# Four-quadrant score products in the first tile of a local attention, and new turns for all engines

## The diff under test

The first tile's scores were 64 x 128 products, one for each head; they become two 64 x 64 products for each head, on the two halves of the queries, as the second tile's already were. The strings of turns are new on all five engines; two pieces of the code are otherwise the only ones touched.

```diff
                     for j in range(NB):
-                        for i in range(2 if t else 1):
+                        for i in range(2):
+
+                            keys, at = slice(WIN * (i + 1) if t else 0, WIN * (i + 1) + P if t else P), slice(j * P, (j + 1) * P)
                             for a, job in enumerate(jobs):
-                                rows, at = slice(FDH * a, FDH * (a + 1)), slice(j * P, (j + 1) * P)
-                                if t == 0:
-                                    pe.matmul(Lo.tile(job)[:, at], q_t[rows, j, 0:P], k_t[rows, j, 0:P], start=(j == 0), stop=False)
-                                else:
-                                    pe.matmul(Lo.tile(job)[WIN * i:WIN * (i + 1), at], q_t[rows, j, P + WIN * i:P + WIN * (i + 1)],
-                                              k_t[rows, j, WIN * (i + 1):WIN * (i + 1) + P], start=(j == 0), stop=False)
+                                rows = slice(FDH * a, FDH * (a + 1))
+                                pe.matmul(Lo.tile(job)[WIN * i:WIN * (i + 1), at], q_t[rows, j, t * P + WIN * i:t * P + WIN * (i + 1)],
+                                          k_t[rows, j, keys], start=(j == 0), stop=False)
...
 TURNS = {
     "sync": (
-        "ggrgrgrgrgrgrgwsrsrwrwxsxsxsxsxsxsxsxsxsxsxsxsxsxszzzzxxzzzz"),
+        "ggrggrgrgrgrgrwsrsrwrwxsxsxsxsxsxsxsxsxsxsxsxsxsxszzxzzxzzzz"),
...
     "gpsimd": (
-        "connggmmmmmmngmgimrmimmmmmmmmmmggmmrmmmmmmmmmmmmmggmnmmmrmmmmmmmmmmmmmggmpmmmmmmmmrmmmmmmmmggmmmmrmmmmmmmmmmmm"
+        "connggmmmmmmngmgrmmmmmmmmmmiimmggmmrmmmmmmmmmmmmmggmnmmmrmmmmmmmmmmmmmggmpmmmmmrmmmmmmmmmmmggmmmrmmmmmmmmmmmmm"
...
```

More of the change, by code:

```diff
@@ L1886 @@
     "sync": (
-        "ggrgrgrgrgrgrgwsrsrwrwxsxsxsxsxsxsxsxsxsxsxsxsxsxszzzzxxzzzz"),
+        "ggrggrgrgrgrgrwsrsrwrwxsxsxsxsxsxsxsxsxsxsxsxsxsxszzxzzxzzzz"),
     "tensor": (
-        "ggggggggggmmgmgggmmggmmggmmggmmggggggggmmmmgggrgggrmmggrmmmrgggmmgmgrmmgmmgmgmmgmgmmmrggmmmgmgggggggggmmmmgggr"
-        "gggrggmmmrmrgggmmgmrmgmmgmmgmgmmgmgmmmmgrgmmgmgmmgggggmgggmmmmmggggggrggmmmmrrgggmmgmrgmmmgmmgmgmmmgrgmmmgmgmm"
-        "mmgrgmmgggmgmgmmgggmmmmmggggggrggmmmmrgggmmgmrgmmgmmgmgmmmmgrgmmmmggmmgmgmmmgggmgmgmmgggmmmrmmgggrgggrggmmmmrr"
@@ L1892 @@
[L1892 to L1896, removed]
@@ L1897 @@
-        "bxssxbbssasabsaasbxssssxbssxxaxbaxaxassaaasssxbxxsbbxsxxaxsssxsssxxbbxxbxbssaaxssasxbbsabbsaxxsssasbssaxbxxxxs"
-        "sssbsabaasaaasabssssbsbbxsbxbbxssxaxxaaxassbsabxabbxxaxxasbxxsxbassbabaaassasasxxxxxbxbbbbssbbassaasabxbbsabsa"
-        "asabssbsssbbaaaaaaasbsbbbbxbxxbxaxxsasxasxabxxbbbsaxxaxbxxabaxxbxxbxxaxaaaabaabbbbxbxxbxxxxx"),
-    "scalar": (
[L1901 to L1909, removed]
@@ new lines @@
+        "ggggggggggmmgmgggmmggmmggmmggmmggggggggmmmmgggrgggrmmgrgmrmmgggmrmgmgrmgmgmgmmgmgmmmmggmmmmgmgggggggggmmmmgggr"
+        "ggrggrgmmmrgggmmgmgmmgmmgmgmmgmgrmmrgmgmmgmgmmmmggggggmmggmgggmgggmmgrgmrmmrgggmmgmrgmmmgmmgmgmmgmgmmmmgrgmrmg"
+        "mgmmggmggmgmmmgmmggmgggmgggmmgrgmrmmrgggmmgmrgmgmmmmgmgmggmmmmgmgmrgrmmgmmmmggggmgmmmgmmggmgggmgggmmgrgmrmmrgg"
+        "gmmgmrgmmmgmmgmgmmgmgmmmmgrgmrmgmgmmggmggmgmmmgmmggmgggmgggmmgrgmrmmrgggmmgmrgmgmmmmgmgmggmmmmgmgmrgrmmgmmmmgg"
+        "ggmgmmmgmmggmgggmgggmmgrgmrmmrgggmmgmrgmmmgmmgmgmmgmgmmmmgrgmmmgmgmmrmggggggggmmmggsmmssssmmssmmmsssssarsrsrss"
@@ new lines @@
+        "srssmmsmmmmsrsmrmmmasmmmmsammsmmmmammmmammmmammmaxxmasxxxxaxsaaxxssxssxssxbaaxbxbssbaasssxbxxsbxsxxxssssxssxxb"
+        "axxbxaxssxaasssbbbbsabsbbssssxxssxxbxabxbxssbaasssbxxxsbxxsxxssssxssxxbaxxbxaxssxaassasabasbbbsbxxassxssxxssxb"
+        "xbassaasssbbbsxbxsxaassxxxssxssabxxassxbxxssxsxbxsbasaaxxssxssxssxaaxaxssbabbbssbsbxbsxxasxxxxssssxssxxaaxxaxb"
+        "xssxbssbasabsaasxxssxssbssxxbaxaxaassbabassasxxxsbxxsxbxbssssxssxxbbaxxbxbssaassasxbxbsabbsaxxsssasbsasxbxxxxs"
+        "sssbsbaaasaaaabsxbbsbsbssbbasaaxxasxxxbbbsbasssasaxabxbxxxbxxbsaxaaasaxbsasabbsbsbsbbasaaxaxssxxxxssxbsabbsaba"
@@ new lines @@
+        "asbsbsssbxsbaxxaasxxxaasaassxbsbbbbsbbaxaaxabbbxabxsaxxxxabaxbxxxxbxbaxaaaabaabbbbxbbxxxxxxx"),
+    "scalar": (
+        "gggggggggggmmmmmmmmmmmgggggmgggmgmmgggggmmggggmmmgggrmmmmmmmmmmmmmmmmmmggggmgmgggmgmmgggggggggmmmgggmmmmmmmmmm"
+        "mrmmmmmmmmmmgggggmmgggmgggmggmgmmggggmmmgggmmmmmmmmmmmmmmmmrmmmmmggmggmmmgmmmgggmgggmggmgmmggggmmmgggmmmmmmmmm"
+        "mmmmmmmrmmmmmmggggmmmgmmmgggmgggmggmgmmggggmmmgggmmmmmmmmmmmmmmmmrmmmmmggmggmmmgmmmgggmgggmggmgmmggggmmmgggmmm"
+        "mmmmmmmmmmmmmrmmmmmmggggmmmgmmmgggmgggmggmgmmggggmmmgggmmmmmmmmmmmmmmmmrmmmmmmmgggggmgggmgmgsmmsssssmmsssssssm"
+        "mmasssssmssssmsmsmmmmsrsmmmmamsmmmsmmmmmmmammmmmmmmmmammsxxxxxxassxxasasxsssxsssxbaaxbssssbxsxssssssssssxxbaxx"
+        "xaxssssabbsbbbsssssssxxsssxxbxbxssabssxsxssssssssssxxbaxxxaxssaassabsbbbssxxbsasxsssxxsssxassssbbsxassxssbssss"
+        "ssaxssxxxssxxbsassxxassasssxxsssxaaxssbbbbssbxsxssassssssssxxaxxxbxassbsssassxxbsssxsssssxxaxaaassbassxsxbssbb"
+        "sssssszssxxbbaxxxssassaxbsbssbxsxssssasssxxxxssssbasaaaasbsxbbsbssbssassaxsabbssssbaxxxbxsxaxaassaabsssbbsbsbs"
+        "sasaxxssxxxxssabbsabsssssssbxssaxaasaasssbsbbbbaazxbabxsbxxxxsaxxxxxbxazaaaabbbbbxxz"),
@@ L1910 @@
     "gpsimd": (
-        "connggmmmmmmngmgimrmimmmmmmmmmmggmmrmmmmmmmmmmmmmggmnmmmrmmmmmmmmmmmmmggmpmmmmmmmmrmmmmmmmmggmmmmrmmmmmmmmmmmm"
-        "mggmpmmmmmmmmrmmmmmmmmggmmrmmmmmmmmmmmmmiomssssmamsmsmpmmsmsmsmsmmmmmmrmmmobspsxssssxiixassbssssxasbsssssxxass"
-        "ssssbxassssssbxxssssssxasbsssssxaxbssssssxsasssssxbxassssssbxssssssaxxbsssssasbassssbssaxbxsssassbxsazzzbzzzss"
-        "xabxxzzzzzz"),
+        "connggmmmmmmngmgrmmmmmmmmmmiimmggmmrmmmmmmmmmmmmmggmnmmmrmmmmmmmmmmmmmggmpmmmmmrmmmmmmmmmmmggmmmrmmmmmmmmmmmmm"
@@ L1915 @@
+        "mggmpmmmmmrmmmmmmmmmmmggmmmrmmmmmmmmmmmiomssssmamsssssrmsmmmmmpmmmmmmmmmmmoabsxspssssxiixassssssbxssbssssxxass"
+        "ssssbxassssssxbxssssssaxsbsssssxxasbsssssxsasssssxxbsasssssbxssssssaxxbssasssbsabssxssassbxxsasssssbazzzbzszsa"
+        "zxbxxzzzzzz"),
     "vector": (
-        "nnnrgggggmmggmggmmggmggmggmggmmgggggmmnrrnggrrmrrrrrmrgggmggmmggmggmmggmggrmrggmmmmmgggggmmrrggrrrrrrrmmgrggmm"
-        "ggmggmggmmggmmggmggmgmggggmrmrmgmgmmrrnnrrrrmmrrgggmrgmggmgmrggmmggmmggmmggmmgmggggmrmrmgmgmmrrpprrrmmgggmrggr"
@@ L1918 @@
[L1918 to L1922, removed]
@@ L1923 @@
-        "bssxsbbsbaassabbabsaaxbasabaabbssxababbsabsbsbxaasazzbbxxbxazzxzasaabbbabzsaasbsxbbaaabbxbxxazzzbxzxxzxz"),
+        "nnnrgggggmmggmggmmggmggmggmggmmgggggmnmrrngrrgrmrrrrmrgggmggmggmggmmggmmggrmrggmmmmmgggggmmrrgrrgrrrrrmgggmggm"
+        "mggrmggmmggmggmmggmmgggggmngrgrmmmrrmmrrnmmrrrgrggmrggmggmmrggmmggmmggmggmmgmmggggmgrgrmmmrrmmrrpmmrpgrggmrggr"
+        "mggmrgmgmgmgrgmgmmggmmgmmggggmngrgrmmmrrmmrrrmmrrrgggmrggmggmmrggmmggmmggmggmmgmmggggmgrgrmmmrrmmrrpmmrpgrggmr"
+        "ggrmggmrgmgmgmgrgmgmmggmmgmmggggmgrgrmmmrrmmrrrmmrrrgggmrggmggmmrggmmggmmggmmggmgggggmomqqmassssarmrsrrmssrrmr"
@@ L1924 @@
+        "srrmrmsrsmmsrmmsmmpmmpamqmmaaammammaamsrarabassbxsppsqssxbsxbbxbsbaassbxxbsxasxssbbsxbaaasassasbbbsssaxabbsxbb"
+        "xsabassxbxsxbasxssbbsxbsaassassssxbbsxabsxaassabbasbaaxxbsxssxabsabbsaxssbbsbsssxsxaaxsabssbxxbsxsxssaasxaabas"
+        "aassbbaasbasbsbsxbsxbbxsbassxaxsxasxsssbbaabsaaxssabbasabbsabssabsbaxsbxbsbsxasaasbbsabaasasabbaaxbxbxabaxbbsa"
+        "bbssbsxsaaasbsbasbaaxasabxaabbsbasabsxbbasbsbsxsbaaxxazzbbzbaaaxabsabbzasabsxzbsaabbazbbxbxxazzbzzxxzxxz"),
 }
```

## The computation

```python
x = L0_attn_x                                   # (8, 256, 128) float32
xn = _layernorm(x)
x = x + _L0_attn_ref(xn, ...) * _silu(_L0_ffn_ref(xn, ...))      # slot attention; 16 routed experts and a shared one
xn = _layernorm(x)
x = x + _L1_attn_ref(xn, ...) * _silu(_L1_ffn_ref(xn, ...))      # encoder, 4 blocks; local attention, 2 layers

# inside _L1_ffn_ref: 8 heads of 64, windows of 64 tokens; a query sees its own window and the one before
sim = jnp.einsum('bhwid,bhwjd->bhwij', bq, bk)
mask = (i < j) | (i > j + WINDOW) | (j == -1)
sim = jnp.where(mask, -jnp.finfo(sim.dtype).max, sim)
attn = jax.nn.softmax(sim, axis=-1)
out = jnp.einsum('bhwij,bhwjd->bhwid', attn, bv)
```

## Where the time went without the edit

| | |
|---|---|
| median of 3 runs | 1205.49 us (1201.71 to 1216.61) |
| the profiled execution | 1206.74 us, its span 1204.1 us |
| TensorE matmul (PE) busy | 1059.1 us, 88% |
| TensorE weight load (PEld) busy | 777.0 us, 65% |
| VectorE (DVE) busy | 958.6 us, 80% |
| ScalarE (ACT) busy | 692.9 us, 58% |
| GpSimd (POOL) busy | 583.8 us, 48% |
| mean granted clock of TensorE | 0.968 |
| chain that ended last | PE 49%, DVE 26%, ACT 10%, issue 8%, POOL 3% |

### One profiled run, no edit

The page is one execution under the profiler, slowest core; times in us unless marked ns, Lnnn a source line. Parts: engine busy times, 40 slices in busy tenths (PEclk is TensorE's granted clock), DMA queues, the critical chain, the costliest instruction groups (busy, mean ns, idle before and its releaser), DMA issues.

```text
span 1204.1 us, 26796 instructions
## 1 busy us (share of the span) xinstructions
PE 1059.1 (88%) x10016; PEld 777.0 (65%) x10032; DVE 958.6 (80%) x2142; ACT 692.9 (58%) x1724; POOL 583.8 (48%) x542
## 2 busy tenths in 40 slices
PE   4987998989999999698899899889988989997987
PEld 3665776767776777466656666466665655764664
DVE  2767778888878887889987977698796888779885
ACT  4362647474747464465666566556766657556453
POOL 3033232333233332747855667367665568275542
PEclk8998999999999999889989999899999999999999
DMA  5021000010001000100500000000000000000001
GB/s 180 2 65 53 12 2 23 2 24 2 15 2 24 2 15 2 36 15 18 176 6 8 13 12 10 3 12 12 10 12 3 13 12 10 3 11 12 19 22 36
DMA packets 25566, 27.25 MB, mean 23 GB/s; under 512 B 8496, under 2 KB 20288, under 8 KB 25440
## 3 DMA queue, kind: packets, MB, share of 16 engines
q1 hardware_dynamic: 25008, 24.77, 7.3%
q10 hardware_dynamic: 432, 0.79, 0.2%
HBM read 16.11 MB, written 2.10 MB: 15 GB/s over the span
## 4 chain that ended last, share of the span: by engine, by line
PE 49%; DVE 26%; ACT 10%; issue 8%; POOL 3%; another core or an unknown queue 1%; DMA 1%; POOLq 0%; SPq 0%; DVEq 0%; ACTq 0%
PE bank L615 4%; PE bank L1342 4%; PE bank L1314 4%; PE bank L606 4%; PE bank L607 3%; PE bank L1306 3%; PE bank L479 3%; ACT sim L1530 3%; PE bank L565 2%; PE bank L1449 2%; DVE l_sq L1787 2%; DVE norm L1783 1%; DVE l_sq L1793 1%; PE bank L459 1%
## 5 line engine op out<-in xcount | busy, mean ns | idle before, releaser
L832 POOL TENSOR_TENSOR y<-y,part 128x256 f32<-128x256 f32 x128 | 97.5, 762 | 231.2 <-ACT part L746 229.2
L746 ACT ACTIVATE part<-bank,mix 128x128 f32<-128x128 f32 x272 | 85.2, 370 | 89.5 <-PE bank L615 80.9
L1640 POOL TENSOR_TENSOR l_turned<-l_qk,l_rot 128x256 f32<-128x256 f32 x128 | 117.0, 945 | 14.1 <-ACT l_qk L1508 14.1
L1648 POOL TENSOR_TENSOR sim<-sim,sim_rec 128x1024 f32<-128x1024 f32 x32 | 60.6, 1897 | 99.6 <-DVE sim_rec L1824 99.6
L1644 POOL TENSOR_TENSOR rnorm<-norm,half_pow 128x16 f32<-128x16 f32 x32 | 105.9, 3308 | 2.6 <-DVE norm L1784 1.2
L1342 PE MATMUL bank<-l_w,l_h 128*128 128x512 f32 x192 | 93.0, 612 | 5.4 <-ACT l_h L1502 4.2
L615 PE MATMUL bank<-w_down_t,hid 128*128 128x128 f32 x544 | 89.8, 290 | 6.4 <-DVE hid L1013 5.5
L615 PEld LDWEIGHTS bank<-w_down_t,hid 128*128 128x128 f32 x544 | 76.7, 195 | 25.5 <-issue 15.7
L737 ACT ACTIVATE tanh_g<-bank 128x256 f32<-128x256 f32 x136 | 53.0, 389 | 65.4 <-PE bank L607 55.3
L1530 ACT ACTIVATE sim<-sim 128x128 f32<-128x128 f32 x256 | 75.2, 296 | 22.0 <-DVE sim L1818 21.9
L606 PE MATMUL bank<-xn_t,w_in_t 128*128 128x256 f32 x272 | 86.8, 401 | 0.2 <-issue 0.2
(11 more groups left out here) (262 smaller groups left out, 2943.2 us busy)
## 6 DMA issues: line engine op xcount, KB each, us to landing
l_v<-l_v SPq DMA_DIRECT2D x32, 128.0 KB, 2.3
e_w<-L_attn_w SPq DMA_DIRECT2D x4, 768.0 KB, 7.2
w_in_t<-L_ffn_w_in SPq DMA_DIRECT2D x4, 512.0 KB, 5.9
kv_chunks<-kv SPq DMA_DIRECT2D x128, 16.0 KB
l_wm<-L_ffn_w SPq DMA_DIRECT2D x2, 789.0 KB, 8.3
l_w<-L_ffn_w SPq DMA_DIRECT2D x2, 768.0 KB, 9.5
w_down_t<-L_ffn_w_down SPq DMA_DIRECT2D x4, 256.0 KB, 6.4
e_row<-L_attn_row SPq DMA_DIRECT2D x2, 512.0 KB, 5.6
```

The lines of the kernel that those rows point to most:

```text
L746: last = act.activation(part[:, n % 2, t, :], M.tile(job)[:, t * D:(t + 1) * D], ACT.Copy, scale=mix[:, p, t, e:e + 1])
L832: ins = pool.tensor_tensor(y[:, p], y[:, p], part[:, n % 2], ALU.add)
L1640: last = pool.tensor_tensor(turned[:, t, hs, to], qk[:, t, hs, src], by, ALU.mult)
L1648: pool.tensor_tensor(sim[:, t], sim[:, t], sim_rec[:, t].unsqueeze(2).to_broadcast([P, FH, P]), ALU.mult).then_inc(SL["weights"], 1)
```

## On the chip

New time over old: 1.0343, so slower.

The changed kernel took 1249.51 us (median of 4 runs, 1245.06 to 1255.5) against 1207.74 us before: a ratio of 1.0343, 95% interval 1.0261 to 1.0425. It is slower by some 42 us; the forecast was 1192 us.

What follows compares the result with a forecast made beforehand. TensorE, 88% busy and carrying half of the chain of waits, was taken to set the pace of both layers. 1205.5 - 10 (set-up turn) - 3 (score products) = about 1192 us, 80% range 1180 to 1203 us.

Steps and rivals of the forecast that it cites:

- The moved set-up turn: GpSimd's second-layer set-up, moved past 95 us: 8.7 us TensorE wait and 2 us clock won, less 1: about 10 us.
- The new products: First tile's scores as 64 x 64 products: 1.11 for 1.35 us a pass, 3.9 us less TensorE over 16, 3 saved.
- The new order elsewhere: Many small waits outside the two priced places, TensorE idle some 145 us in all: plus or minus 8 us, no lean.
- The way to the other side: Redrawn turns put an engine behind a late piece in several second-layer passes, 1.5 us each: 24 lost against 13 won, 1217 us.

## Afterwards

### Why the prediction was wrong

The forecast was 1192 us, within 1180 to 1203, with a chance of 3% for slower by over 2%. The kernel took 1249.51 us against 1207.74, ratio 1.0343. Below, x1 is the first layer's result for a sequence, and a stretch is the time from one sequence's x1 to the next. Where runs beside different runs of the kernel before are compared, their ratios to it are used, times 1207.74 us.

**The main cause: the DMA queue's turns put the stores of five sequences behind the next chunk copies.** In the first layer SyncE, which issues the DMAs, now issues 16 copies of k and v chunks (11.7 us, 0.73 us each) before the store of a finished sequence and the load that stands behind it. VectorE has pieces in its string that need three of those loads, and stood still three times, 9.1, 8.95 and 9.35 us, with TensorE mostly at half clock afterwards (granted clock 0.62 from 280 to 286 us). With only this change of one letter made in the kernel before, it took 1256.7 us against 1208.67, 48 us more, which is more than the whole loss; with only this one undone in the changed kernel, 1230.89 instead of 1249.51 us, 18.6 less (20.8 by the ratios). The Trainium skill, "DMA: Bandwidth & Descriptors", section "Anatomy of one DMA — SWDGE (gpsimd) path", says that a semaphore wait happens on the issuing sequencer before dispatch, not in the DMA engines; the section describes the DMAs of GpSimd, while these go out from SyncE. The traces agree as far as they show it: the DMA engines were busy for 0.13 of the window from 268 to 274 us, and the store of an x1 begun at 261.94 us went out at 273.34, when its issuer came to it.

**The second cause: the first layer's redrawn compute turns.** With the stores early, these turns cost 19.8 us by the ratios: 1.0171 with them (1230.89 us), 1.0007 with the old ones in the same kernel (1206.29 us; 24.6 us by these medians, which come from two chips). From the 2nd x1 to the 6th a stretch is 63.7 to 66.1 us with them and 60.1 to 61.9 with the old ones. One part is shown: at the handover between sequences TensorE has too few expert products to cover the softmax, idles (3.20 us busy of 6) and then runs at a granted clock of 0.58; with three expert pieces moved there the clock stayed at 1.00, and two stretches that had lost clock were 2.3 and 2.4 us shorter (the whole kernel 4.6 us by the ratios, with intervals that overlap). The Trainium skill, "TensorE: Matmul & The Clock Gate", Part 1, puts it as "the default state is throttled, and activity releases the throttle"; the traces agree: 1.00 (2.4 GHz) with the pause filled, and 0.50 (1.2 GHz) in the two windows from 284.5 to 296.5 us, during TensorE's 14.46 us wait and at its end, when only the stores were late. The rest of the 19.8 us is not split further, and its cause stays open.

In the changed kernel the two weigh about the same. The late stores are called the main cause because alone, with the old compute turns, they cost more than the whole loss. The two do not add up: the new compute turns copy k and v earlier and so shorten the waits for the late loads, from some 14 us to 9, 42.0 us in all to 27.4. That is some 15 us of the 26 by which the late stores cost less beside the new turns (by the ratios 20.8 us against 46.7); the rest of the difference is not explained.

Point by point:

- *The moved set-up turn gives 10 us.* Right. Moved alone it gave 9.5 us (1199.2 against 1208.67 us, ratio 0.9917, interval 0.9891 to 0.9942), and in the changed kernel the first x1 comes 8 us earlier (one execution each).
- *The new products free 3.9 us of TensorE, 3 us of them on the path.* Mis-sized. Alone they gave 1207.26 us, ratio 0.999 (0.9966 to 1.0015). TensorE spent 39.0 us on all score products, against 39.8: 0.8 us less. The forecast compared two means of different clocks, 84 ns for the old form and 35 for the new. The old form's mean had passes at half clock in it (2.08 us for 16 products, against 1.16 at full clock), while the second tile's, from which the new form's price was taken, ran at full clock each time (1.10 us for 32). At full clock the first tile's new group takes 1.10 us too, so that a pass wins 0.06 us and 16 passes 1 us; at half clock it takes 1.99.
- *The new order elsewhere is worth plus or minus 8 us with no lean.* This is the step that failed. By the ratios it was some 53 us to the bad side: 20.8 for the late stores, 19.8 for the first layer's compute turns, and some 12 for the turns from the place on where the two layers mix (1.0007 against 0.9917 for the set-up turn alone, and the 0.001 that the products gave; the traces show 7 us of it in the one mixed stretch). The order of the DMA queue stood in the diff, letter by letter, and the sum priced only the set-up turn of all the new strings; a store moved behind 16 issues could have been priced from the trace of the kernel before, where the issues took 11.7 us each time and VectorE's first piece with the stored tokens began 6.1 us after x1 (258.72 against 252.62 us) without a wait. The largest part was three waits, not noise.
- *The way to the other side was a late piece in several passes of the second layer, 1217 us.* The kind was right and the place wrong: the loss is in the first layer. What follows its last x1 took 637.0 us against 636.4. Where the two layers mix, the stretch is 62.9 us instead of 55.4; that loss stays with the old turns of the first layer (62.2 us) and is not there with the new products alone (54.7 us), so it comes from the turns of the mixed part.

The sum of what was measured, by medians: 1208.7 before; 1199.2 with the set-up turn; 1206.3 with the products and the turns from the mixed part on; 1230.9 with the first layer's compute turns; 1249.5 with the late stores. The third and the last were not taken beside the others, and the kernel before ran at 1205.93 and 1207.74 us beside them; as ratios to it the four are 0.9917, 1.0007, 1.0171 and 1.0343, and these are to be trusted before the medians.

### What to carry to other kernels

Where engines follow a fixed order, read the order of the engine that issues DMAs first, and count its issue time as work: 16 small copies were 11.7 us, and the store and load behind them made VectorE, and TensorE after it, wait. A new order is no noise term; for each moved letter ask what it stands behind now, and which engine's next piece needs its result. Filling one visible pause is worth what the trace shows there (9.5 us for moving GpSimd's set-up turns), while a pause on TensorE costs again in the half-clock stretch that follows it. And before two means per instruction are compared, look at the clock in which each was taken: a form that ran partly at half clock looks dearer than it is.

### What the runs showed of the hardware

- Issuing a copy of 16 KB between on-chip tiles, on 8 partitions, took the queue 0.73 us, a store of 32 KB 0.62 us (2.48 for four), the 256 KB token load 0.39 us: the time of an issue did not follow the bytes.
- TensorE's clock fell at the handover of a sequence with no wait longer than 1.30 us in TensorE's timeline: 0.85 in the window in which it was busy for 3.20 of 6 us, 0.58 in the next.
- At full clock 32 products of 64 x 64 took 1.10 us and the 16 products of 64 x 128 for the same scores 1.16 us; at half clock 1.99 and 2.08 us. Splitting the products onto four quadrants won 5% of their time, not the 18% that the two means (1.11 for 1.35 us) had promised.
